# Eight tiles as one unrolled sequence, values in strips, the mask inside the scores, and only tails zeroed

### What is the reference?

```python
h = patches(x) @ W_tok.T                                   # 1024 x 192
h = layernorm(h + attention1(h))                           # per-head qkv weights, softmax(q k / sqrt(192)) v
x1 = layernorm-affine(h); a = attention2(x1)               # softmax(q k * 16 ** -0.5) v
x = h + a @ proj_w.T + proj_b
t = layernorm-affine(x)
top_val, top_idx = top_k(t @ gate_w.T + gate_b, 2)         # 8 experts
cw = scatter(softmax(top_val))
for e in range(8):
    out += cw[:, e:e + 1] * (gelu(t @ w1[e].T + b1[e]) @ w2[e].T + b2[e])
h = layernorm(h + x + out)
```

### Which lines change?

The two turns of the loop become one straight sequence of eight tiles, A to H. A tile uses the buffers and banks of its number modulo 4, so E follows A, and so on; the stages of E to H stand among those of A to D where the new ORDER puts them. Gates are now taken tile by tile, and "pick", "exd" and "send" are stages of their own.

The product of the values is made in strips: for each quad of 32 tokens and each group of three heads one product with 32 output columns, which lands in the partitions where the block-diagonal layout wants it; the copies out of PSUM then take all four quads at once, 4 per tile and attention. The heads are numbered otherwise for this. The mask between the two images of a quad, a product of its own before, is now two more rows of queries and keys, which are filled once by transfers.

The zeroing of all of `rows_in` goes away. Each expert has 128 rows more of room, and when the counts are known, 128 zero rows are written behind each expert's last row. The experts' weights are loaded one expert at a time behind the projections of the first attention, and the second group's patches ahead of them.

```diff
-    "tokA tokB turnA tokC turnB qk0A turnC qk0B v0A qk0C s0A tokD v0B s0B pt0A turnD v0C s0C pt0B av0A qk0D "
...
+    "av1C at1B av1D ln1A proj1B at1C at1D gateA proj1C norm1B norm1C tokE ln1B proj1D turnE ln1C gateB qk0E pickB "
+    "exdB norm1D tokF gateC s0E rankB ln1D tokG v0E turnG gateD pickD turnF qk0G exdD sendA sendB pt0E rankD sendD "
...
+    "ln1F proj1H gateE gateF pickF norm1G exdF norm1H rankF ln1G ln1H gateG gateH sendF pickH exdH rankH sendE sendG "
+    "sendH "
...
-        def v_part(t, q, h):
-            return bank(t, True)[QT * q:QT * q + QT, 0:D].rearrange("p (c n) -> p c n", c=KC)[:, :, HD * h:HD * h + HD]
+        def v_part(t, h):
+            return bank(t, True)[QT * h:QT * h + QT, 0:D].rearrange("p (q c n) -> p q c n", q=4, c=KC)
...
-                for q in range(ACT_QUADS, 4):
-                    for h in range(HK):
-                        ins = nc.vector.tensor_copy(vbd_part(t, q, h), v_part(t, q, h))
+                for h in range(ACT_GROUPS, HK):
+                    ins = nc.vector.tensor_copy(vbd_part(t % TG, h), v_part(t, h))
...
-                for c in range(NC_):
+                for q in range(4):
                     if a == 0:
-                        ins = mm(bank(t, True)[:, c * FC:(c + 1) * FC], lnT[:, c, t], wqkv1[:, c, 2], start=True, stop=True)
+                        for h in range(HK):
+                            ins = mm(bank(t, True)[QT * h:QT * h + QT, q * n:(q + 1) * n], lnT[:, h // 2, u, QT * q:QT * q + QT],
+                                     wqkv1[:, h // 2, 2, h % 2 * n:(h % 2 + 1) * n], start=True, stop=True, skip_group_check=True)
                     else:
-                        ins = mm(bank(t, True)[:, 0:D], lnT[0:FC, c, t], wqkv2[:, c, 2 * D:3 * D],
-                                 start=(c == 0), stop=(c == NC_ - 1))
+                        for c in range(NC_):
+                            for h in range(HK):
+                                ins = mm(bank(t, True)[QT * h:QT * h + QT, q * n:(q + 1) * n], lnT[0:FC, c, u, QT * q:QT * q + QT],
+                                         wqkv2[:, c, 2 * D + h * n:2 * D + (h + 1) * n],
+                                         start=(c == 0), stop=(c == NC_ - 1), skip_group_check=True)
...
-                mm(bank(t)[:, 0:H * QT], mask_q[:], mask_k[:], start=True, stop=False, skip_group_check=True)
...
-            for e in range(E + 1):
-                last = min((e + 1) * CAP, E * CAP + P)
-                sp.dma_start(rows_in[e * CAP:last].rearrange("(r p) d -> p r d", p=P),
...
+            for t in range(TG, NT):
+                after("tok", t - TG)
+                load_x(t)
...
             for e in range(E):
...
+                after("proj0", e)
+                load_expert(e)
...
+            def zero_tail(eng, e):
+                first = eng.value_load(tail[0:1, e:e + 1], min_val=0, max_val=E * RS - P)
+                eng.dma_start(rows_in[bass.ds(first, P)], empty[:]).then_inc(s_zeroed, 16)
+
+            sp.wait_ge(s_tail, 1)
+            for e in range(E // 2):
+                zero_tail(sp, e)
+            sp.wait_ge(s_xr, NT)
             sp.dma_start(acc[0:T].rearrange("(n p) d -> p n d", p=P), xr[:]).then_inc(s_acc, 16)
...
-            sp.wait_ge(s_scat, 32 * NT)
+            for pair in (NT // 2 - 2, NT // 2 - 1):
+                sp.wait_ge(*scattered(pair))
+            sp.wait_ge(s_zeroed, 16 * (E + 1))
...
-            with pe.Fori(0, G) as g:
-                for stage, t in ORDER:
-                    if stage in stages:
-                        stages[stage](t, g)
+            for stage, t in ORDER:
+                if stage in stages:
+                    stages[stage](t)
```

More of the change, by code:

```diff
@@ L34 @@
 TG = 4
-G = NT // TG
 H, HD, N_IMG = 12, 16, 16
@@ L39 @@
 ACT_HEADS = 2
-ACT_QUADS = 2
+ACT_GROUPS = 2
 VW = HD + 1
@@ L51 @@
 CAP = T
+RS = CAP + P
 RW = D + 2 * E
@@ L58, with nth @@
 NEG = -1e30
-ORDER = [(stage[:-1], "ABCD".index(stage[-1])) for stage in (
[4 rows of a table removed]
-    "norm1C ln1C rankB gateD rankD").split()]
-def nth(stage, t, g=0, both=True):
+ORDER = [(stage[:-1], "ABCDEFGH".index(stage[-1])) for stage in (
[4 rows of a table added]
+    "exdB norm1D tokF gateC s0E rankB ln1D tokG v0E turnG gateD pickD turnF qk0G exdD sendA sendB pt0E rankD sendD "
[3 rows of a table added]
+    "ln1F proj1H gateE gateF pickF norm1G exdF norm1H rankF ln1G ln1H gateG gateH sendF pickH exdH rankH sendE sendG "
+    "sendH "
+).split()]
+def nth(stage, t, both=True):
     def kind(s):
@@ L76, in nth @@
     same = [s for s in ORDER if kind(s[0]) == kind(stage)]
-    return g * len(same) + (same.index((stage, t)) + 1)
-def later(stage, t):
-    return max((t - 1, t), key=lambda u: nth(stage, u))
+    return same.index((stage, t)) + 1
 C_ID, C_U, C_HM, C_IO, C_TOK, C_END = np.cumsum([0, P, P, HC, BLOCKS + 1, TG + XB + 1]).tolist()
@@ L173, in vit_block @@
         qk = sb("qk", [P, 2 * NC_ * TG * P])
[L174 removed]
+        qT, kT = (qk[0:FC + 2, i * NC_ * TG * P:(i + 1) * NC_ * TG * P].rearrange("p (c n) -> p c n", c=NC_) for i in range(2))
         big = sb("big", [P, NC_ * HC * TG * P])
         big2 = sb("big2", [P, TG * 4 * KC * HK * VW])
[L179 removed]
+        kbd = big[0:FC + 2].rearrange("p (c h n) -> p c h n", c=NC_, h=HC)
         vbd = big2[:].rearrange("p (t q c n) -> p t q c n", t=TG, q=4, c=KC)
@@ L221, in vit_block @@
         rowf = sb("rowf", [P, BLOCKS])
+        tail = sb("tail", [P, E], I32)
         tab_e = sb("tab_e", [P, BLOCKS], I32)
@@ L252, in vit_block @@
             "tok h hT lnT k_mm k_ev q_mm q_ev kbd v_mm v_act v_dve score scaled prob pt_mm pt_ev av at at_mm at_ev "
-            "proj var rstd res x1_there ln_mm ln_ev gate dif exd hot rank slot").split()}
-        s_counted, s_run, s_scat, s_left, s_xr, s_acc = sems("s_counted s_run s_scat s_left s_xr s_acc")
+            "proj var rstd res x1_there ln_mm ln_ev gate lg dif exd hot rank slot").split()}
+        s_counted, s_run, s_xr, s_acc, s_tail = sems("s_counted s_run s_xr s_acc s_tail")
+        s_scat = [sem(f"s_scat{k}") for k in range(2)]
         s_dve, s_pool, s_dve_setup, s_pool_setup, s_tables, s_stats, s_y_biased = sems(
@@ L272, in bank, with vbd_part, pair_of, scattered @@
         def bank(t, second=False):
-            return ps[:, TG * second + t, :]
-        def v_part(t, q, h):
-            return bank(t, True)[QT * q:QT * q + QT, 0:D].rearrange("p (c n) -> p c n", c=KC)[:, :, HD * h:HD * h + HD]
[L279 to L284, removed]
+            return ps[:, TG * second + t % TG, :]
+        def v_part(t, h):
+            return bank(t, True)[QT * h:QT * h + QT, 0:D].rearrange("p (q c n) -> p q c n", q=4, c=KC)
+        def vbd_part(t, h):
+            return vbd[QT * h:QT * h + QT, t, :, :, VW * h:VW * h + HD]
+        def pair_of(t):
+            return t // 2
+        def scattered(pair):
+            return s_scat[pair % 2], 16 * 4 * (pair // 2 + 1)
         def up_bank(b, m):
@@ L303, in _, with load_x, after, load_expert @@
         def _(sp):
-            def load_x(t, n):
-                sp.dma_start(xin[:, t], x[n]).then_inc(s_x[t], 16)
+            def load_x(t):
+                sp.dma_start(xin[:, t % TG], x[t]).then_inc(s_x[t % TG], 16)
+            def after(stage, t):
+                sp.wait_ge(S[{"tok": "tok", "s": "score", "proj": "proj"}[stage.rstrip("01")]], nth(stage, t))
+            def load_expert(e):
+                sp.dma_start(w1s[0:FC, e, 0:HID], w1[:, e, 0]).then_inc(s_wmoe, 16)
+                sp.dma_start(w1s[FC:P, e, 0:HID], w1[0:P - FC, e, 1]).then_inc(s_wmoe, 16)
+                for u in range(2):
+                    sp.dma_start(w1s[u * KB:(u + 1) * KB, e, HID:WU].rearrange("p (j n) -> p j n", n=P),
+                                 w1[P - FC:FC, e, 1].rearrange("p (j u n) -> p j u n", u=2, n=P)[:, :, u]).then_inc(s_wmoe, 16)
+                sp.dma_start(w2s[:, e], w2[:, e]).then_inc(s_wmoe, 16)
             halves = [slice(k, k + KIN // 2) for k in (0, KIN // 2)]
@@ L332, in _ @@
[L332 to L341, removed]
@@ L352, in _ @@
-            sp.wait_ge(s_xr, TG + NT)
+            sp.dma_start(rows_in[E * RS:], empty[:]).then_inc(s_zeroed, 16)
+            for e in range(E):
+                after("proj0", e)
+                load_expert(e)
+                if e == 0:
+                    sp.dma_start(b2s[:], b2.partition_broadcast(P)).then_inc(s_wmoe, 16)
+                if e == TG:
+                    sp.dma_start(acc[T:].rearrange("(r p) d -> p r d", p=P),
+                                 empty[:, 0:D].unsqueeze(1).broadcast_to([P, NT + XB, D])).then_inc(s_acc, 16)
@@ L359, in load_rows @@
+            sp.wait_ge(s_zeroed, 16 * (E + 1))
             def load_rows(i, b):
-                first = sp.value_load(tab_row[0:1, bass.ds(i, 1)], min_val=0, max_val=E * CAP)
+                first = sp.value_load(tab_row[0:1, bass.ds(i, 1)], min_val=0, max_val=E * RS)
```

(189 more changed lines are left out.)

221 lines of the change are left out of this document (96 added, 125 removed), and 9 rows, old and new, of the table ORDER.

### What did one profiled run look like?

The page is one execution under the profiler, slowest core; times in us unless marked ns, Lnnn a source line. Parts: engine busy times, 40 slices in busy tenths (PEclk is TensorE's granted clock), DMA queues, the critical chain, the costliest instruction groups (busy, mean ns, idle before and its releaser), DMA issues.

```text
span 288.8 us, 7042 instructions
## 1 busy us (share of the span) xinstructions
PE 234.4 (81%) x2192; PEld 203.7 (71%) x2193; DVE 157.6 (55%) x593; ACT 158.2 (55%) x511; POOL 86.7 (30%) x101
## 2 busy tenths in 40 slices
PE   8997898696699789887635699999999999999300
PEld 8974587474697558666424499999999999999200
DVE  4388888858509888887866023324333342432244
ACT  1478677634327866783430376566666656664004
POOL 5000370014650027101465004334242433424413
PEclk9999999959589999997955599999999999999855
DMA  7899999999990000000041203231323323231373
GB/s 238 247 332 329 336 353 252 233 237 230 236 297 3 0 0 0 0 0 0 3 164 61 61 0 52 37 57 28 57 43 43 52 33 57 33 53 19 39 218 109
DMA packets 30828, 32.80 MB, mean 114 GB/s; under 512 B 3207, under 2 KB 27001, under 8 KB 30812
## 3 DMA queue, kind: packets, MB, share of 16 engines
q1 hardware_dynamic: 25526, 27.80, 35.3%
q0 software_dynamic: 4080, 3.97, 9.3%
q10 hardware_dynamic: 1206, 0.83, 0.9%
HBM read 18.95 MB, written 13.64 MB: 113 GB/s over the span
## 4 chain that ended last, share of the span: by engine, by line
PE 49%; DVE 26%; ACT 8%; issue 6%; DMA 5%; POOL 4%; SPq 1%; ACTq 0%; DVEq 0%; POOLq 0%
PE ps L1019 17%; PE ps L1007 11%; DVE sb_big L630 8%; PE ps L1011 7%; PE ps L873 4%; DVE sb_big L622 4%; PE ps L954 3%; POOL rows_in L429 2%; DVE sb_mx L636 2%; DVE sb_sc L638 2%; DMA sb_xin<-patches 2%; PE ps L878 1%; ACT sb_qk L487 1%; ACT sb_big L490 1%; POOL sb_rstd L403 1%
## 5 line engine op out<-in xcount | busy, mean ns | idle before, releaser
L453 POOL DMA_INDIRECT acc<-sb_xin,sb_tok_g x23 | 36.1, 1571 | 78.4 <-DVE sb_xin L799 78.4
L550 ACT ACTIVATE sb_big<-ps,sb_b1s 128x128 f32<-128x128 f32 x138 | 38.1, 375 | 27.2 <-PE ps L1011 27.2
L1019 PE MATMUL ps<-sb_w2s,sb_big 128*128 x276 | 50.8, 334 | 0.0
L1019 PEld LDWEIGHTS ps<-sb_w2s,sb_big 128*128 128x128 f32 x276 | 44.2, 190 | 2.7
L403 POOL TENSOR_TENSOR sb_rstd<-sb_ve,sb_minus_half 128x2 f32<-128x2 f32 (+1 forms) x16 | 10.4, 649 | 93.7 <-DVE sb_ve L662 93.7
L1007 PE MATMUL ps<-sb_qk,sb_big 128*128 128x128 f32 x276 | 36.0, 282 | 0.4 <-ACT sb_qk L542 0.4
L1007 PEld LDWEIGHTS ps<-sb_qk,sb_big 128*128 128x128 f32 x276 | 33.9, 198 | 0.9 <-issue 0.9
L794 DVE TENSOR_SCALAR sb_tok_g<-sb_qk,sb_cst 128x1 int32 x23 | 4.9, 214 | 51.9 <-PE ps L1019 51.9
L786 DVE COPY sb_big<-sb_w1s 128x1152 f32 x23 | 18.0, 781 | 22.6 <-issue 12.8
L622 DVE TENSOR_SCALAR sb_big<-sb_qk,sb_cst 96x256 f32<-96x256 f32 x64 | 18.2, 345 | 19.4 <-ACT sb_qk L487 19.3
L630 DVE COPY sb_big<-ps 32x48 f32<-32x48 f32 x128 | 26.6, 208 | 2.1
(11 more groups left out here) (144 smaller groups left out, 389.2 us busy)
## 6 DMA issues: line engine op xcount, KB each, us to landing
rows_in<-sb_empty SPq DMA_DIRECT2D x8, 832.0 KB, 10.7
sb_w2s<-w SPq DMA_DIRECT2D x8, 576.0 KB, 14.4
sb_qk<-rows_in SPq DMA_DIRECT2D x23, 104.0 KB, 1.9
sb_xin<-patches SPq DMA_DIRECT2D x6, 384.0 KB, 5.5
sb_w1s<-w SPq DMA_DIRECT2D x8, 288.0 KB, 13.4
sb_w1s<-w SPq DMA_DIRECT2D x24, 96.0 KB, 14.0
acc<-sb_empty SPq DMA_DIRECT2D x1, 1152.0 KB, 8.4
sb_xin<-patches SPq DMA_DIRECT2D x4, 192.0 KB, 4.9
```

What stands on the lines that cost most here:

```text
L453: nc.gpsimd.indirect_dma_start(out=acc, out_offset=bass.IndirectOffsetOnAxis(ap=tok_g[:, b], axis=0), in_=yb[:, b], in_offset=None, comput ...
L550: ins = nc.scalar.activation(hid[:, b, m], up_bank(b, m), ACT.Gelu, bias=b1s[:, bass.ds(e, 1), m:m + 1].rearrange("p o n -> p (o n)"))
L1019: ins = mm(ps[:, 6 + b, 0:D], hid[:, b, m], w2s[:, bass.ds(e, 1), m].rearrange("p o n -> p (o n)"), start=(m == 0), stop=(m == MH - 1))
```

### How long did it take before?

| what | before |
|---|---|
| time, median of 3 runs | 290.12 us (289.75 to 290.41) |
| the profiled execution: time, span | 290.62 us, 288.8 us |
| PE, DVE, ACT, POOL busy | 234.4, 157.6, 158.2, 86.7 us |
| chain that ended last, by engine | PE 49%, DVE 26%, ACT 8%, issue 6%, DMA 5%, POOL 4% |
| HBM read, written | 18.95 MB, 13.64 MB |
| first rows of the experts loaded | at 158.5 us |

### What did the forecast say?

In the attention half no single engine was taken as the limit; engines run dry between the two tile groups. 290.1 - 10 (overlap) - 5 (lighter copies) + 2 (tails, row loads) = 277 us, range 267 to 286.

### What happened to the run time?

The edit saved 3.7% of the run time.

The kernel takes 279.43 us (median of 4 runs, 278.64 to 280.52) against 290.02 us: a ratio of 0.9633, 95% interval 0.9602 to 0.9664, or 10.6 us less. The profiled execution took 279.28 us, with a span of 277.4 us. Ratios compare runs that share a state of the chip, so some runs can stay out of a ratio, and the median over all runs of a kernel need not be its ratio times the median of before.

What follows compares the result with a forecast made beforehand.

Steps and rivals of the forecast that it cites:

- The overlap: Where the two groups meet (60 to 85 us), starting E and F before C and D end gains 10 us.
- The lighter copies: In attention, value copies falling from 16 to 4 per tile gain 5 us, net of TensorE's extra 3 us.
- The worse case: On TensorE, the value records cost 35 ns each, making up to 8 us of extra work instead of about 3.
- The rest: Tail writes beside the last scatters, and the residual-row write queued ahead of the first row loads, lose 2 us.
- The bulk zeroing brings nothing by itself: Taking out the 6.8 MB zeroing, off the chain of waits, gains nothing except earlier arrival of the second group's patches.
- The expert stage stays: The expert stage, some 130 us, stays as it is.

### Why the prediction came out as it did

I had forecast 277 us, within 267 to 286, as 290.1 less 10 for the overlap of the two groups, less 5 for the lighter copies of the values, plus 2 for the tails; 279.43 us were measured, a ratio of 0.9633. The main cause is the new order of stages, in which the second four tiles start among the last stages of the first four: with the order of before put back alone the ratio rose to 1.0059, which is 12.4 us. The second is the strips, the values' product in 32-column pieces that lets the copies out of PSUM be 4 instead of 16 per tile: with the old products and copies put back alone it rose to 0.9853, 6.4 us. Against both stand 6.1 us that the rest of the change costs (mask rows, zeroed tails, unrolled code, moved loads), since with both undone the ratio was 1.0211.

- *The overlap, 10 us.* It was read from a stretch of 25 us around the end of the first group in which TensorE was busy 20.1 us at a granted clock of 0.73 and 0.67. That held: 12.4 us with strips and 10.4 without. In the same stretch TensorE is now busy 24.6 us at 0.93 and 1.00.
- *The lighter copies, 5 us net.* The net held, 6.4 us in the new order and 4.4 in the old, though the forecast had credited this term with the mask products too, which neither comparison contains; its parts did not hold. I priced the 32-column products at the 26 ns of the attention's and expected 20 us of them; they took 13.1 us, 17 ns each, so that with the mask product gone TensorE has 3.9 us less to do, not 3 more. (The worse case, 8 us more at 35 ns a record, was also wrongly added up: those figures give 10.) What I had not counted is that TensorE stops while the profile shows nothing it waits for: 5.4 us in four stops in or beside the strips of the second attention. VectorE's copies came out at 11.5 us, as estimated.
- *The rest, plus 2 us.* This is the step that failed by size: 6.1 us were measured. The tail, the 128 zero rows behind each expert's rows, was sized well: the stretch of the last scatters grew by 2.56 us, 2.08 of it in the landing of the last one, from 2.35 to 4.43 us, and it is back at 2.35 us when the tail writes are taken out. The start was left out of the sum. The mask, before a product of 5.2 us in all on TensorE, became two transfers of small packets that run beside the first patches. The second half of the first tile's patches then lands at 9.13 us instead of 6.4; TensorE is idle from 6 to 8 us, its granted clock is 0.50 from 8 to 14 us, and the second tile is embedded at 15.0 us instead of 10.0. With those two transfers held back until the patches had landed it was embedded at 10.0 us, and the ratio was 0.9400, 6.8 us less, of which the trace shows 5.0 at the start. By the ratios one wait thus gives back about as much as the whole rest of the change costs.
- *"The bulk zeroing brings nothing by itself."* This step said that leaving out the zeroing of all rows gains no time. By the traces of the kernel with strips this was wrong; the times alone do not settle it. With the zeroing put back and the tails dropped, the tail's 2.1 us came back, and yet the ratio was 0.9725 (0.9650 to 0.9800), by its middle value 2.7 us slower, though the intervals just touch: a stop of TensorE among the strips went from 1.25 to 5.64 us while the weights, which the zeroing had delayed into these microseconds, held the DMA engines at a share of 1.04, and the stops on the chain of waits sum to 9.3 us instead of 5.4.
- *The expert stage stays.* It did: 106.96 us before, 107.28 after, from its first product to its last.

The total came close because the two gains were larger by 1.8 us in sum (16.8 for 15) and the rest costlier by 4.1. That these errors nearly cancel is luck.

Of small packets the Trainium skill says ("DMA: Bandwidth & Descriptors", "Why small descriptors are slow (HBM only)") that a fixed cost per packet weighs the more the shorter the packet is. The trace agrees in direction: the queue that fills the mask rows carries 510 packets in the first 12 us instead of 118, for 0.10 MB instead of 0.04, and the DMA engines move 79 to 111 GB/s around 5 us, where the kernel before moves 294 to 344 and the one with the two transfers held back 232 to 414.

### What carries over to other kernels?

Find the stretch where all engines are half idle and the clock is low, and ask what could run there; here that paid more than any cheaper instruction. When a product or a constant is turned into a transfer, look at what that transfer runs beside: here 56 KB in small packets beside the first inputs cost 6.8 us by the ratios and 5.0 us at the start of the trace, against the 10.6 us that the whole change gained. After unrolling into many small products, look for idle time that the profile puts down to "issue", and compare it with the DMA share of the same microseconds and with the packets of the instruction queue just ahead of it.

### What did the runs show of the hardware?

In the five traced kernels with strips TensorE stops fourteen times in or beside a run of short records, while the profile shows nothing that it waits for: 0.75 to 1.54 us where the DMA engines are idle during the stop (shares of 0.00 to 0.04), and 1.67 to 5.64 us where they are busy (shares of 0.65 and more). With the wide products in their place no stop on the chain of waits is longer than 0.56 us. In the changed kernel the granted clock was 0.55 and 0.50 in the stretches of the two shorter stops, which follow the longer ones.

The queue of instructions moved 18 packets and 0.29 MB, against 8 and 0.13 MB before and 12 with the wide products in the new order. Its packets fit the stops: in the changed kernel they begin at 50.45, 54.72, 109.69 and 113.59 us, and each of the four stops ends 2.6 to 3.1 us after one of these; over all fourteen stops it is 2.3 to 3.1 us. Among the strips of the second attention they lie some 4 us apart; with the wide products, 7 us or more until 130 us. Ahead of the stop of 5.64 us, with the DMA engines full, the next packet began only 7.7 us after the last one (56.07 after 48.34). So TensorE most likely waits there for its next block of instructions, and traffic makes that block late; it remains an inference, as no row names the wait. The Trainium skill ("Runtime: NRT & Kernel Launch", "Instruction fetch mechanics") says that an engine's sequencer fetches its instructions over a DMA queue of its own in blocks of 16 KiB, and that the cost is mostly hidden. The size agrees with the trace (0.29 MB in 18 packets is 16 KB each); by the reading above the cost was not hidden where records are as short as 17 ns: 5.4 us in four stops.

Products of 32 output columns and 48 elements, four column groups after one another, took 17 ns a record (768 in 13.1 us), against 26 ns for those with 68 elements (384 in 9.9 us).
